# One-hot scatter tiles of the second expert-choice run: made on GpSimd ahead of the high part of y, instead of on VectorE

## The diff under test

The four writes of `spread` of a batch move into a method that takes the engine. In the first expert-choice run (`self.after is None`) VectorE still makes them, at the same place. In the second run GpSimd makes them, in the same step, after `again` (the normalised tokens of a later batch) and ahead of `yhi` (the high part of y). The wait for the scatter of batch b - 2 goes with them.

```diff
@@ -1221,6 +1221,13 @@
+    def spread_tokens(self, eng, b, ub):
+
+        for n in range(EP):
+            at = self.slot_token[:, bass.ds(b - self.o, 1), n]
+            i = eng.tensor_scalar(self.spread[:, ub, n, :], self.sh.iota_tok[:, :], at, None, ALU.is_equal)
+        i.then_inc(self.spread_done, 1)
+
@@ -1540,13 +1547,6 @@
-        def spread(b, ub):
-            need(dve, self.scattered, b - 1)
-            for n in range(EP):
-                at = self.slot_token[:, bass.ds(b - self.o, 1), n]
-                i = dve.tensor_scalar(self.spread[:, ub, n, :], sh.iota_tok[:, :], at, None, ALU.is_equal)
-            i.then_inc(self.spread_done, 1)
-
@@ -1586,8 +1586,9 @@
-                if e % 2 and self.has(self.back(g, e)):
-                    spread(self.back(g, e), ((e - 1) // 2) % 2)
+                if e % 2 and self.has(self.back(g, e)) and self.after is None:
+                    need(dve, self.scattered, self.back(g, e) - 1)
+                    self.spread_tokens(dve, self.back(g, e), ((e - 1) // 2) % 2)
@@ -1639,6 +1640,9 @@
                 b = self.back(g, e)
                 if self.has(b):
+                    if self.after is not None:
+                        need(pool, self.scattered, b - 1)
+                        self.spread_tokens(pool, b, ((e - 1) // 2) % 2)
                     yhi(b, ((e - 1) // 2) % 2)
```

## The computation

```python
def _L0_ffn_ref(x, gate_w, w1, w2):
    B, T, C = x.shape                       # 32, 256, 128
    E = gate_w.shape[1]                     # 8
    cap = int(EXPERT_CAPACITY * T / E)      # 64
    scores = jnp.einsum('BTC,CE->BTE', x, gate_w)
    probs = jax.nn.softmax(scores, axis=-1)
    probs_et = jnp.transpose(probs, (0, 2, 1))
    top_p, top_idx = jax.lax.top_k(probs_et, cap)
    xin = jnp.take_along_axis(x[:, None, :, :], top_idx[..., None], axis=2)
    h = jax.nn.gelu(jnp.einsum('BElC,ECH->BElH', xin, w1), approximate=False)
    y = jnp.einsum('BElH,EHC->BElC', h, w2)
    y = y * top_p[..., None]
    b_idx = jnp.arange(B)[:, None, None]
    out = jnp.zeros((B, T, C), x.dtype).at[b_idx, top_idx].add(y)
    return out
...
    x = x + 0.5 * _L0_ffn_ref(_layernorm(x, axis=-1), L0_ffn_gate_w, L0_ffn_w1, L0_ffn_w2)
    x = x + _L0_attn_ref(...)
    x = x + 0.5 * _L0_ffn_ref(_layernorm(x, axis=-1), L0_ffn_gate_w, L0_ffn_w1, L0_ffn_w2)
    x = x + 0.5 * _L1_ffn_ref(...)
```

## Where the time went without the edit

| | us |
|---|---|
| median of three runs | 1673.44 |
| the profiled execution's own time | 1678.24 |
| its span in the profile | 1676.5 |
| TensorE busy | 1451.7 (87%) |
| VectorE busy | 1312.8 (78%) |
| ScalarE busy | 1078.9 (64%) |
| GpSimd busy | 1061.9 (63%) |
| the 128 one-hot writes of the second run (L1547) | 561.1 to 841.6, first and last start |

### Its profile

How to read it: one execution, slowest core, us unless ns; L and a number is a source line. 1 busy time by engine, 2 the same in 40 slices (tenths; PEclk the granted TensorE clock), 3 DMA queues, 4 the chain that set the end, 5 groups by cost and what they waited for, 6 DMA issues and landing times.

```text
span 1676.5 us, 38904 instructions
## 1 busy us (share of the span) xinstructions
PE 1451.7 (87%) x10269; PEld 1341.4 (80%) x10269; DVE 1312.8 (78%) x3982; ACT 1078.9 (64%) x2728; POOL 1061.9 (63%) x1680
## 2 busy tenths in 40 slices
PE   8799999889967999989759999685999992299996
PEld 8699999868856999988639999684888871199995
DVE  7789999779987888998877777544888984577774
ACT  4588888747735888867526676484777740066674
POOL 7528888676652244464668766641688987776665
PEclk9999999989976999999859999856989975599998
DMA  6111100390001111110312221131222201222210
GB/s 202 52 33 33 32 32 26 92 219 1 1 1 52 39 28 32 32 39 18 130 41 79 69 64 51 32 89 66 87 79 77 81 21 40 64 78 64 63 50 9
DMA packets 93273, 96.29 MB, mean 57 GB/s; under 512 B 12072, under 2 KB 75709, under 8 KB 92576
## 3 DMA queue, kind: packets, MB, share of 16 engines
q1 hardware_dynamic: 83168, 76.70, 16.0%
q0 software_dynamic: 9920, 17.35, 3.1%
HBM read 63.75 MB, written 33.78 MB: 58 GB/s over the span
## 4 chain that ended last, share of the span: by engine, by line
PE 70%; DVE 14%; POOL 6%; issue 5%; ACT 4%; DMA 1%; POOLq 0%; DVEq 0%; SPq 0%; ACTq 0%
PE banks L641 6%; PE banks L630 4%; PE banks L621 4%; PE banks L622 4%; PE banks L623 4%; PE banks L1262 3%; PE banks L1275 3%; PE banks L1264 3%; PE banks L1263 3%; PE banks L1276 3%; PE banks L1277 3%; PE banks L1302 3%; PE banks L1809 2%; PE banks L1810 2%; PE banks L642 2%
## 5 line engine op out<-in xcount | busy, mean ns | idle before, releaser
L1535 DVE TENSOR_TENSOR choice_hlo<-choice_h,choice_hhi 128x512 fp32r<-128x512 f32 x256 | 179.0, 740 | 26.8 <-ACT choice_hhi L1382 26.0
L1374 ACT ACTIVATE choice_h<-banks 128x512 f32<-128x512 f32 x256 | 152.5, 600 | 67.0 <-PE banks L1264 50.8
L912 DVE SCALAR_TENSOR_TENSOR top_h<-top_silu,top_xs,banks 128x176 f32<-128x176 f32 x364 | 128.5, 395 | 56.7 <-ACT top_silu L700 56.7
L948 POOL DMA_INDIRECT rt_rows<-X,top_slot x128 | 134.0, 1047 | 50.0 <-issue 35.6
L700 ACT ACTIVATE top_silu<-banks,top_xs 128x352 f32<-128x352 f32 x182 | 101.0, 555 | 88.6 <-PE banks L623 88.6
L1262 PE MATMUL banks<-choice_xin_hi,ec_w_hi 128*128 128x256 f32 x512 | 150.4, 294 | 4.8 <-ACT choice_xin_lo L1367 3.6
L1275 PE MATMUL banks<-choice_hhi,ec_w_hi 128*128 128x256 f32 x512 | 147.9, 289 | 4.9 <-DVE choice_hlo L1535 4.9
L1382 ACT ACTIVATE choice_hhi<-choice_h 128x512 fp32r<-128x512 f32 x256 | 146.5, 625 | 0.0
L1264 PE MATMUL banks<-choice_xin_hi,ec_w_lo 128*128 128x256 f32 x512 | 146.4, 286 | 0.0
L1263 PE MATMUL banks<-choice_xin_lo,ec_w_hi 128*128 128x256 f32 x512 | 146.4, 286 | 0.0
L1277 PE MATMUL banks<-choice_hhi,ec_w_lo 128*128 128x256 f32 x512 | 144.9, 283 | 0.0
(11 more groups left out here) (348 smaller groups left out, 5345.9 us busy)
## 6 DMA issues: line engine op xcount, KB each, us to landing
choice_token_row<-choice_tokens SPq DMA_DIRECT2D x64, 256.0 KB, 3.2
mlstm_run_row<-mlstm_run SPq DMA_DIRECT2D x32, 512.0 KB, 3.6
rt_rows<-rt_blank SPq DMA_DIRECT2D x2, 6188.0 KB, 36.5
top_xs<-rt_rows SPq DMA_DIRECT2D x182, 68.0 KB
X<-in_x SPq DMA_DIRECT2D x8, 512.0 KB, 7.0
ec_stage<-in_ec_w SPq DMA_DIRECT2D x2, 2048.0 KB
X<-rt_y SPq DMA_DIRECT2D x8, 512.0 KB, 6.8
rt_rows<-X,top_slot POOLq DMA_INDIRECT x128
```

The source lines that it names most:

```text
L1535: dve.tensor_tensor(flat(self.hlo), self.h[:, c, :], flat(self.hhi).bitcast(F32), ALU.subtract).then_inc(self.hlo_done, 1)
```

## Expected

TensorE was taken to bound the second expert-choice run until about 680 us, then to wait 15.7 us for VectorE; 8 us won less 2.5 us given back made about 5.5 us less: 1668 us, range 1656 to 1680 us.

## Measured

The kernel now needs 2.0% more time.

The kernel after the change takes 1706.15 us (median of four runs, 1703.84 to 1710.2) where the kernel before took 1674.96 us on the same chip. The ratio over all runs is 1.0198, with a 95% interval of 1.016 to 1.0235: slower by about 2%, 31 us between the medians and some 33 us by the ratio. The profiled span went from 1676.5 to 1702.0 us.

What follows compares the result with a forecast made beforehand.

Steps and rivals of the forecast that it cites:

- Cost of one write: One-hot write of 128x256 on GpSimd, second expert-choice run: 0.462 us as for its one-input pass, about 1.9 us for four.
- that rival: GpSimd's per-partition comparison takes near 0.9 us, four 3.7 us, over the 3.5 us gap: about 1685 us; slower by over 0.5%: 0.18.
- The gap in GpSimd: GpSimd idles ahead of the high part of y, 95.0 us over 27 batches, 3.5 us each; new work mostly costs no time.
- TensorE's full stretch: Second expert-choice run up to about 680 us: TensorE busy 50.00 of 50 us, so VectorE's relief cannot shorten it.
- Stretches with row sends and the drain: Where GpSimd also sends rows the gap is gone, and its drain chain lengthens about 1 us a batch: 2.5 us given back.
- VectorE's relief: Four writes a batch off VectorE, 49 us over 32 batches; 8 us won from waits after 680 us and the drain's routing.

## Afterwards

### Why the prediction was wrong

The main cause, shown: on GpSimd the comparison that makes a one-hot tile of 128x256 takes 910 ns at least and 1086 ns in the mean, and four of them a batch leave GpSimd no time. VectorE then waits for what GpSimd makes behind them, and TensorE for VectorE. With the four writes replaced, in the same place and with the same waits, by a product and sum with constants of 410 ns, the kernel took 1680.8 us instead of 1706.2 us; the ratio to before fell from 1.0198 to 1.0054.

- **Cost of one write, wrong, and the step that failed first.** I took 0.462 us for a write of 128x256 from GpSimd's copy of that size, so 1.9 us for four. That copy is a product and a sum with constants, and the new write is a comparison with one operand per partition. It measured 1.086 us in the mean over 128 writes, 4.3 us a batch. I had named a comparison of near 0.9 us as the way to a slower kernel, at 1685 us, and gave a kernel slower by over 0.5% a chance of only 0.18; the mechanism of that rival came true, but 0.9 us and 1685 us were both too small. The row of one form was taken as the price of another.
- **The gap in GpSimd, wrong.** I held 3.5 us of idle time a batch against 1.9 us of new work, so that mostly nothing would be lost. The 3.5 us was a mean over batches with different gaps. Where the layer needs 8.73 us a batch and no rows are sent, GpSimd worked for 4.46 us and was free for 4.27 us. The new writes took 4.38 us in the batch shown, and three of the old passes changed (0.67 to 1.17, 0.84 to 0.61 and 0.41 to 0.93 us), which gives 9.6 us a batch. With only two of the four tiles on GpSimd those batches went back to their old pace (70.3 us for eight, 70.2 before, 74.7 after the change), which shows a threshold there.
- **TensorE's full stretch as a safe one, wrong.** I said nothing could be gained up to 680 us as TensorE filled it, which held: with the tiles made by neither engine eight batches took 70.0 us where they had taken 70.2. But a full engine protects from gain, not from loss: TensorE fell from 50.00 to 47.70 us of 50 when GpSimd became slower than it.
- **Stretches with row sends and the drain, right in kind, much too small.** I said that the gap is gone where GpSimd also sends rows, and allowed 2.5 us to be given back for that and the drain. With short writes of 0.41 us the price was 14.7 us (ratio 1.0054 against 0.9966 with no tiles made after the first two batches), nearly all in the sends and the drain. The four batches among the first sends had almost no gap to begin with: before the change GpSimd stood idle ahead of their high parts of y for 0, 0, 1.91 and 0.29 us. So even the short writes came on top of a full round there. With the real writes these four batches took 55.8 us instead of 43.2 us, the nine after them 83.4 us instead of 70.1 us.
- **VectorE's relief, nearly right.** I counted 8 us won, from 15.7 us of TensorE's waits for VectorE; the same view has 2.7 us more, for the low part of h, which I left out. With the tiles made by neither engine the kernel was 5.7 us faster (ratio 0.9966, interval 0.9951 to 0.9982), so the relief is real, though 49 us less of VectorE's work buys no more than that.
- **The place ahead of the high part of y is not the main cause.** The short writes stood in the same place, and the ratio fell to 1.0054. With the high part made first and the real writes behind it the kernel took 1711.7 us, and VectorE waited 59.2 us for the low part of x instead, which needs GpSimd's high part of x.

The steps between the four kernels, by ratios of 1675 us: -5.7 us for VectorE's relief, +14.7 us for four writes of the short form, +24.1 us because the comparison is longer than that form. They add up to the loss of 33 us by construction, and by the intervals of the ratios they are uncertain by about 3, 5 and 8 us. Even had the price of a write been as I assumed, the kernel would not have been faster: with writes of 0.41 us it was 0.3% to 0.8% slower than before. Whether another place would make short writes cheaper was not run.

The Trainium skill, "GPSIMD Engine Reference", Engine selection, calls one-input operations on GpSimd "roughly line-rate". The runs come near that for the product and sum (396 ns for a tile of 128x256, where VectorE took 320 ns for its one-hot write of that size) and differ for the comparison (847 ns or more); the measurement decides.

The mean of 1086 ns stands over a minimum of 910 ns, which is 22 us over 128 writes. The trace after the change says when: the 48 writes during which VectorE was idle, but for 20 ns at most, took 910 to 952 ns, 920 in the mean; the 80 others took 1186 ns in the mean. Of these 80, 59 overlapped a VectorE pass with two inputs in SBUF (a tensor-tensor operation that reads no bank of PSUM) and took 1235 ns in the mean, up to 1994. One that began at 648.32 us, while VectorE ran tensor passes, took 1.68 us. The Trainium skill, "SBUF — State Buffer", Who interferes with whom, says that a VectorE instruction with two SBUF inputs contends with a GpSimd instruction that reads SBUF, and one in a 2-port mode contends too, for a shared port pair. The trace is in line with that, but no run took VectorE's passes away, so contention as the reason is argued from the overlaps and not shown. It matters here: at 920 ns a write and with the old passes as they were, a round would be 4.46 + 4 x 0.92 = 8.1 us, an estimate from these rows, which is under 8.73 us. By that estimate the early batches would have kept their pace. Why GpSimd is quick only with the product and sum stays open.

### What to carry to other kernels

Before work is moved to another engine, its price must come from a row of the same operation and operands on that engine; here a copy of 0.46 us stood in for a comparison of 1.09 us. Add up the receiving engine's work for one round in each stage, its fullest stage above all, and hold it against the round's length: idle time averaged over a stretch hides the rounds that have none. When the sum was over the length, the one other order tried did not help. Giving GpSimd only two of the four tiles did, 1685.6 us instead of 1706.2, but that too was slower than the 1675 us with none.

### What the runs showed of the hardware

- GpSimd's time for one write of 128x256 hangs on the pair of operations. Minima: product then sum, 396 ns with constants and 473 ns with a per-partition factor; a product alone 862 ns with a constant and 929 ns per partition; a comparison alone 847 ns with a constant and 910 ns per partition; a comparison followed by a product 1068 and 1155 ns. So adding a sum of 0.0 to a product halved its time, and adding a product to a comparison lengthened it.
- VectorE made the same one-hot write in 320 ns at least, where GpSimd took 910 ns at least.
- GpSimd's one-hot write took 910 to 952 ns in all 48 cases in which VectorE was idle, but for 20 ns at most, and up to 1994 ns in those in which it worked.
- From 630 to 680 us VectorE's busy time was 44.20 us before, 37.86 us with the tiles made by neither engine and 33.81 us after the change: the first step is the writes taken away, the second is VectorE waiting for GpSimd. TensorE's granted clock stayed at 1.00, so the time lost there is rest of TensorE, not clock.
- From 730 to 780 us TensorE's mean granted clock was 0.97 before (46.34 us busy) and 0.91 after (43.38 us). It was 1.00 with short writes (43.96 us) and with two tiles on each engine (41.35 us), so less busy time in this stretch did not by itself go with a lower clock.
